# Attention's query tiles taken in the order 0, 2, 4, 6, 7, 5, 3, 1, in a fused attention and mixture-of-experts layer

### What does this kernel compute?

```python
def attention(x, w_attn, w_proj):              # x: (1, 1024, 256), normalised
    q, k, v = split(x @ w_attn)                # 16 heads of 16
    att = where(causal, q @ k.T / 4, -inf)
    return (softmax(att) @ v) @ w_proj

def ffn(x, norm_w, router_w, w1, w2, sg, su, sd):
    h = rmsnorm(x) * norm_w
    topk_w, ids = top_k(softmax(h @ router_w.T), 4)          # of 32 experts
    g, u = split(ragged_dot(h[tokens sorted by expert], w1))
    ys = ragged_dot(silu(g) * u, w2)
    routed = sum over the 4 experts of a token of topk_w * ys
    return x + routed + silu(h @ sg) * (h @ su) @ sd

x = x + attention(layernorm(x))
x = x + ffn(layernorm(x))
```

### What was edited?

Place i in the order now holds query tile ORDER[i]: 0, 2, 4, 6, 7, 5, 3, 1. Everything that was indexed by the tile as data (widths, masks, columns, the rows of x, h and the slots) goes by ORDER[i]; everything that counts (semaphores, steps, buffers) goes by the place i. The two 512-query halves of the stacked queries change places in memory. The prelude makes 12 units of row maxima as before, which are now the four of tile 0 and eight of the 16 of tile 2; the others are spread over steps 0 to 82 instead of 0 to 74. The chains of the tiles at places 1 to 4 have the wide spacing (before: tiles 3 to 5), the one at place 6 keeps a spacing of its own, and the others have the short one. The chain of a tile begins two steps behind its last unit, or four if it and the next are wide, and its last group of value sums is cut to match. The first half of the second-layer weights is loaded from step 80 (before: 32), and its two last quarters at steps 92 and 96 (before: 88 and 96). The shared expert does its upper half first, and the scatters of the tile at place 6 stand one step apart instead of two. The diff, without the shared expert's order and the places where an index i only becomes ORDER[i]:

```diff
 MAX_LEAD = 6
+ORDER = (0, 2, 4, 6, 7, 5, 3, 1)
+PLACE = tuple(ORDER.index(t) for t in range(TILES))
+WIDE = tuple(sum(t >= 4 for t in ORDER[:n]) for n in range(TILES))
+SHARED = (4, 5, 6, 7, 0, 1, 2, 3)
...
         first.append(len(units))
-        width = (i + 1) * P
+        width = (ORDER[i] + 1) * P
...
+    def settle(i):
+
+        return 4 if ORDER[i] >= 4 and ORDER[i + 1] >= 4 else 2
...
     for g, (i, of) in enumerate(GROUPS):
-        parts = 1 if g == len(GROUPS) - 1 else len(of)
+        parts = 1 if g == len(GROUPS) - 1 else settle(i) if i + 1 < TILES and of[-1] + 1 == B_FIRST[i + 1] else len(of)
         for n in range(parts):
-            j0, j1 = (i + 1) * n // parts, (i + 1) * (n + 1) // parts
+            tiles = ORDER[i] + 1
+            j0, j1 = tiles * n // parts, tiles * (n + 1) // parts
...
-    PRE = A_LAST[1] + 1
+    PRE = 12
...
     prelude += [("rows", a) for a in range(10, PRE)]
-    end_at = {2: 8, 3: 16, 4: 26, 5: 39, 6: 56, 7: 74}
+    end_at = {1: 2, 2: 10, 3: 26, 4: 42, 5: 56, 6: 70, 7: 82}
     begin = 0
-    for i in range(2, TILES):
+    for i in range(1, TILES):
         assert end_at[i] <= B_FIRST[i] - MAX_LEAD
-        todo = range(A_FIRST[i], A_LAST[i] + 1)
+        todo = range(max(PRE, A_FIRST[i]), A_LAST[i] + 1)
...
     for i in range(TILES):
-        s = B_FIRST[i + 1] + (2 if i < 4 else 4) if i + 1 < TILES else NB + 1
-
-        spread = 3 <= i < TILES - 1
+        s = B_FIRST[i + 1] + settle(i) if i + 1 < TILES else NB + 1
+
+        spread = 1 <= i < 5
         y, proj, norm, h, h_turn, logits, rank = (2, 4, 6, 8, 9, 11, 13) if spread else (1, 2, 3, 4, 4, 5, 7)
         if i == TILES - 2:
             y, proj, norm, h, h_turn, logits, rank = 1, 3, 4, 5, 6, 7, 9
...
         for k in range(TOPK):
-            pool_at[min(s + rank + 1 + k * (1 if i == TILES - 1 else 2), STEPS - 1)].append(("scatter", TOPK * i + k))
+            pool_at[min(s + rank + 1 + k * (1 if i >= TILES - 2 else 2), STEPS - 1)].append(("scatter", TOPK * i + k))
...
             s = B_FIRST[i] - MAX_LEAD + 1
-            if i >= 4:
+            if ORDER[i] >= 4:
...
             rows = slice(at, ROWS, PARTS)
-            dst = k_stack[rows, heads, cols] if keys else q_stack[rows, chunk, heads, :]
+            dst = k_stack[rows, heads, cols] if keys else q_stack[rows, CHUNKS - 1 - chunk, heads, :]
...
-            return q_stack[rows, i // PER_CHUNK, h, i % PER_CHUNK * P:(i % PER_CHUNK + 1) * P]
+            t = ORDER[i]
+            return q_stack[rows, CHUNKS - 1 - t // PER_CHUNK, h, t % PER_CHUNK * P:(t % PER_CHUNK + 1) * P]
...
-            sp.wait_ge(scored, B_FIRST[PER_CHUNK])
+            place_max(sp, 7)
+            sp.wait_ge(scored, B_FIRST[PLACE[3]])
             load_w2(0, EXPERTS // 2)
-            place_max(sp, 7)
-            for e in (EXPERTS // 2, 3 * EXPERTS // 4):
-                sp.wait_ge(scored, B_FIRST[TILES - 1] + e + EXPERTS // 4 - EXPERTS // 2)
+            for n, e in enumerate((EXPERTS // 2, 3 * EXPERTS // 4)):
+                sp.wait_ge(scored, B_FIRST[TILES - 1] + 4 * (n + 1))
...
             def turn_max(i):
-                if i >= 4:
-                    pe.wait_ge(max_joined, i - 3)
+                if ORDER[i] >= 4:
+                    pe.wait_ge(max_joined, WIDE[i] + 1)
...
```

More of the change, by code:

```diff
@@ L90, in prob_units @@
         first.append(len(units))
-        per = 2 if i < 4 else 1
+        per = 2 if ORDER[i] < 4 else 1
         for h in range(0, HEADS, per):
@@ L608, in mask @@
                 v = prob(u).rearrange("p (a q) -> p a q", a=2 if len(heads) == 2 else 1)
-                v = v[:, :, i * P:(i + 1) * P]
+                v = v[:, :, ORDER[i] * P:(ORDER[i] + 1) * P]
                 pool.affine_select(out=v, in_=v, compare_op=ALU.is_ge, fill=0.0, base=0,
@@ L620, in _ @@
                             pool.wait_ge(fronts_cleared, 16)
-                        pool.indirect_dma_start(xs_dram, bass.IndirectOffsetOnAxis(slot_i[:, i:i + 1], 0),
-                                                h_tok[:, i // TOPK, :], None).then_inc(scattered, 16)
+                        pool.indirect_dma_start(xs_dram, bass.IndirectOffsetOnAxis(slot_i[:, TOPK * ORDER[i // TOPK] + i % TOPK:TOPK * ORDER[i // TOPK] + i % TOPK + 1], 0),
+                                                h_tok[:, ORDER[i // TOPK], :], None).then_inc(scattered, 16)
                         continue
@@ L692, in score_rows @@
                 i, heads, k0, kw, part, diagonal = A_UNITS[a]
-                for chunk in range(i // PER_CHUNK + 1):
+                for chunk in range(ORDER[i] // PER_CHUNK + 1):
                     for half in range(heads[-1] // 8 + 1):
@@ L724, in score_keys @@
                 bank = 2 + 2 * (u % 2)
-                for jt in range(i + 1):
+                for jt in range(ORDER[i] + 1):
                     for n, h in enumerate(heads):
@@ L740, in sum_values @@
                 for jt in range(j0, j1):
-                    if jt == i:
+                    if jt == ORDER[i]:
                         pe.wait_ge(masked, of[-1] + 1)
@@ L747, in sum_values @@
                             last = pe.matmul(ps[c:c + VW, 6, (h // 4) * P:(h // 4 + 1) * P], v_ext[:, jt, h, :],
-                                             prob(u)[:, at:at + P], start=(jt == 0), stop=(jt == i))
-                if j1 == i + 1:
+                                             prob(u)[:, at:at + P], start=(jt == 0), stop=(jt == ORDER[i]))
+                if j1 == ORDER[i] + 1:
                     last.then_inc(summed, len(of))
@@ L771, in job @@
                     for c in range(DC):
-                        last = pe.transpose(ps[:, 7, c * P:(c + 1) * P], h_tok[:, i, c * P:(c + 1) * P], ident[:, :])
+                        last = pe.transpose(ps[:, 7, c * P:(c + 1) * P], h_tok[:, ORDER[i], c * P:(c + 1) * P], ident[:, :])
                 elif what == "logits":
                     for c in range(DC):
-                        last = pe.matmul(ps[:, 7, D:D + EXPERTS], h_feat[:, c, i * P:(i + 1) * P], router_feat[:, c, :],
+                        last = pe.matmul(ps[:, 7, D:D + EXPERTS], h_feat[:, c, ORDER[i] * P:(ORDER[i] + 1) * P], router_feat[:, c, :],
                                          start=(c == 0), stop=(c == DC - 1))
@@ L779, in job @@
                     pe.wait_ge(chosen_ready, i + 1)
-                    last = pe.matmul(ps[:, 7, 0:EXPERTS], before_b[:, :], chosen[:, i, :], start=True, stop=(i == 0))
+                    last = pe.matmul(ps[:, 7, 0:EXPERTS], before_b[:, :], chosen[:, ORDER[i], :], start=True, stop=(i == 0))
                     for t in range(i):
-                        last = pe.matmul(ps[:, 7, 0:EXPERTS], ones_b[:, :], chosen[:, t, :], start=False, stop=(t == i - 1))
+                        last = pe.matmul(ps[:, 7, 0:EXPERTS], ones_b[:, :], chosen[:, ORDER[t], :], start=False, stop=(t == i - 1))
                     if i == TILES - 1:
@@ L790, in up @@
             def up(n, half):
-                chunk, inner = n // 2, n % 2
+                chunk, inner = SHARED[2 * n] // PER_CHUNK, n % 2
                 if (n, half) == (0, 0):
@@ L803, in up, with shared_out @@
                     last.then_inc(shared_up, 1)
[L805 to L810, removed]
+            def shared_out(n):
+                t = SHARED[n]
+                if n % 4 == 0:
+                    pe.wait_ge(shared_ready, 2 * (n // 4) + 2)
+                if n >= 2:
+                    pe.wait_ge(shared_added, n - 1)
                 for c in range(2):
-                    last = pe.matmul(ps[:, (6, 4)[t % 2], 0:D], shared_act[:, c, t * P:(t + 1) * P],
+                    last = pe.matmul(ps[:, (6, 4)[n % 2], 0:D], shared_act[:, c, t * P:(t + 1) * P],
                                      sd_sb[:, c, :], start=(c == 0), stop=(c == 1))
@@ L977, in exp @@
                 if len(heads) == 2:
-                    n = (i + 1) * P
+                    n = (ORDER[i] + 1) * P
                     act.activation(prob(u).rearrange("p (a q) -> p a q", a=2)[:, :, 0:n],
@@ L990, in job @@
                         act.wait_ge(h_ready, i)
-                    act.activation(h_raw[:, :], x_sb[:, i, :], ACT.Identity, bias=shift2[:, i % 2, 1:2],
+                    act.activation(h_raw[:, :], x_sb[:, ORDER[i], :], ACT.Identity, bias=shift2[:, i % 2, 1:2],
                                    scale=rstd2[:, i % 2, 1:2]).then_inc(h_raw_ready, 1)
@@ L995, in job @@
                     act.wait_ge(h_raw_ready, i + 1)
-                    act.activation(base[:, i, :], x_sb[:, i, :], ACT.Identity, bias=shift2[:, i % 2, 0:1],
+                    act.activation(base[:, ORDER[i], :], x_sb[:, ORDER[i], :], ACT.Identity, bias=shift2[:, i % 2, 0:1],
                                    scale=scale_base[:, i % 2, :]).then_inc(base_ready, 1)
@@ L999, in job @@
                 act.wait_ge(misc_made, turn[what.replace("copy", "turn"), i] + 1)
-                dst = y_feat[:, :, :] if what == "y_copy" else h_feat[:, :, i * P:(i + 1) * P]
```

(37 more changed lines are left out.)

### Where does the old version spend its time?

How to read it: one execution, slowest core, us unless ns; L and a number is a source line. 1 busy time by engine, 2 the same in 40 slices (tenths; PEclk the granted TensorE clock), 3 DMA queues, 4 the chain that set the end, 5 groups by cost and what they waited for, 6 DMA issues and landing times.

```text
span 397.6 us, 8563 instructions
## 1 busy us (share of the span) xinstructions
PE 323.1 (81%) x3007; PEld 217.7 (55%) x3008; DVE 242.1 (61%) x637; ACT 159.5 (40%) x305; POOL 158.8 (40%) x258
## 2 busy tenths in 40 slices
PE   0758879898988979979989879779999999999300
PEld 0327544454645545546666635468878888888200
DVE  3323667876979788777522336975555555555377
ACT  1244333433554436465677552133333333333000
POOL 5242442324354415324335514025555555555400
PEclk9999977958999999999999998999999999999955
DMA  5074667932553121051004461123544555453295
GB/s 195 10 191 124 187 177 246 296 96 82 186 168 118 37 80 43 15 192 64 15 16 148 149 223 53 55 66 118 163 153 149 158 156 159 142 152 117 88 353 167
DMA packets 45327, 52.77 MB, mean 133 GB/s; under 512 B 4720, under 2 KB 41744, under 8 KB 45296
## 3 DMA queue, kind: packets, MB, share of 16 engines
q1 hardware_dynamic: 37952, 35.95, 30.0%
q0 software_dynamic: 4944, 13.51, 9.9%
q10 hardware_dynamic: 2400, 2.89, 2.0%
HBM read 28.08 MB, written 17.83 MB: 115 GB/s over the span
## 4 chain that ended last, share of the span: by engine, by line
PE 64%; DVE 19%; issue 4%; ACT 4%; DMA 4%; POOL 3%; SPq 1%; ACTq 0%; POOLq 0%; DVEq 0%
PE ps L906 14%; PE ps L747 8%; PE ps L703 7%; PE ps L917 7%; PE ps L728 5%; DVE row_max L1082 5%; DVE x_sb L1307 4%; PE ps L676 4%; PE ps L884 3%; PE ps L800 3%; PE ps L767 2%; DMA router_sb<-in_L_ffn_router_w 2%; PE ps L911 2%; DVE pos_onehot L1266 2%; PE ps L706 1%
## 5 line engine op out<-in xcount | busy, mean ns | idle before, releaser
L1082 DVE TENSOR_REDUCE row_max<-ps 128x1 f32<-128x512 f32 (+3 forms) x152 | 92.9, 654 | 16.5 <-PE ps L706 13.3
L645 POOL DMA_INDIRECT pair_dram<-ys_sb,row_i x63 | 60.6, 962 | 52.3 <-DVE ys_sb L1292 41.2
L703 PE MATMUL ps<-k_stack,q_stack 96*128 96x512 bf16 (+3 forms) x192 | 57.9, 355 | 11.4 <-DVE row_max L1082 10.4
L906 PE MATMUL ps<-w_sb,xs_feat 128*128 x252 | 66.2, 385 | 1.2 <-ACT xs_feat L1040 0.5
L906 PEld LDWEIGHTS ps<-w_sb,xs_feat 128*128 128x128 f32 x252 | 46.5, 190 | 12.3 <-issue 6.7
L728 PE MATMUL ps<-q_stack,k_stack 98*128 98x128 bf16 x576 | 50.6, 226 | 3.0 <-issue 1.8
L728 PEld LDWEIGHTS ps<-q_stack,k_stack 98*128 98x128 bf16 x576 | 37.7, 102 | 15.3 <-issue 9.2
L1034 ACT ACTIVATE silu_sb<-ps 128x128 f32<-128x128 f32 x63 | 17.5, 278 | 63.3 <-PE ps L906 63.3
L1275 DVE COPY act_feat<-ps 128x128 f32<-128x128 f32 x63 | 18.4, 292 | 37.8 <-PE ps L911 37.7
L621 POOL DMA_INDIRECT xs_dram<-h_tok,slot_i x32 | 32.2, 1008 | 16.0 <-DVE slot_i L1170 10.6
L917 PE MATMUL ps<-w_sb,act_feat 128*128 x126 | 37.8, 382 | 0.0
(11 more groups left out here) (159 smaller groups left out, 457.0 us busy)
## 6 DMA issues: line engine op xcount, KB each, us to landing
w_sb<-in_L_ffn_w SPq DMA_DIRECT2D x8, 1024.0 KB, 6.1
xs_tok<-xs_dram SPq DMA_DIRECT2D x63, 128.0 KB, 2.2
xs_dram<-zeros SPq DMA_DIRECT2D x1, 4096.0 KB, 14.8
gathered<-pair_dram SPq DMA_DIRECT2D x8, 512.0 KB, 7.3
q_stack<-parts SPq DMA_DIRECT2D x20, 128.0 KB, 2.4
k_stack<-parts SPq DMA_DIRECT2D x20, 128.0 KB, 2.5
w_sb<-in_L_ffn_w SPq DMA_DIRECT2D x1, 2048.0 KB, 8.5
w_sb<-in_L_ffn_w ACTq DMA_DIRECT2D x1, 2048.0 KB, 10.2
```

The source lines that it names most:

```text
L645: pool.indirect_dma_start(pair_dram, bass.IndirectOffsetOnAxis(row_i[:, b:b + 1], 0), ys_sb[:, b % RING, :], None).then_inc(ys_stored[b % ...
L703: last = pe.matmul(ps[:, a % 2, n * kw:(n + 1) * kw], query(slice(0, ROWS), i, h), k_stack[0:ROWS, h, k0:k0 + kw], start=True, stop=not di ...
L906: last = pe.matmul(ps[:, n % 2, 0:D], xs_feat[:, r, c, :], w1_sb[:, bass.ds(at + c * EXPERTS * D, D)], start=(c == 0), stop=(c == DC - 1))
L1082: dve.tensor_reduce(row_max[:, part, i, heads[0]:heads[-1] + 1], ps[:, a % 2, 0:len(heads) * kw].rearrange("p (h k) -> p h k", h=len(heads ...
```

### What were the times without the change?

| | |
|---|---|
| median of 3 runs | 399.49 us (399.01 to 400.3) |
| profiled execution: time, span | 399.4 us, 397.6 us |
| mean granted TensorE clock | 0.938 |
| busy: TensorE, its weight loads | 323.1 us (81%), 217.7 us (55%) |
| busy: VectorE, ScalarE, GpSimd | 242.1 us (61%), 159.5 us (40%), 158.8 us (40%) |
| row maxima on VectorE (L1082) | 152 instructions, 92.9 us, mean 654 ns |
| attention's second pass | about 54 to 226 us |
| expert blocks | about 264 to 372 us |

### What did the forecast say?

It took the kernel as bound by TensorE and VectorE in turn until about 226 us, and summed -5 - 2 + 3.5 + 1 = -2.5 us to 397.0 us, range 390.0 to 402.5.

### Did it help?

The kernel now needs 2.8% more time.

The kernel takes 413.51 us (median of 4 runs, 408.67 to 416.25) against 399.89 us before (median of 4 runs, 399.01 to 401.47). By the medians it is 13.6 us slower; the ratio is 1.0277, with an interval of 1.0210 to 1.0344. The run of 416.25 us was in a slower state of the chip, and the ratio leaves it out.

What follows compares the result with a forecast made beforehand.

Steps and rivals of the forecast that it cites:

- the largest term: Between 100 and 190 us, TensorE's weight loads for maxima wait 14.4 us for VectorE; a third gained by spreading maxima: -5 us.
- The premise: Until about 226 us: while row maxima are due, VectorE is over 8 of 10 us busy; afterwards 3.4 of 10 us.
- The short last unit: At attention's end: the last exponential (1.03 us) and value sums (1.99 us) become those of tile 1, estimated -2 us.
- The chain of tile 3 beside tile 1: At the end: tile 3's top-four and rank jobs queue before the last tile's, +3.5 us, plus +1 us for the gap.
- The gaps: At the end, beside tile 1: its six remaining steps give TensorE only some 6 us of work, +1 us.
- The strongest way to a slower time: Chains of tiles 5 and 3 stall TensorE fully, then a stretch at 0.69 of the clock: 403 us; slower given 0.30.

### Why was the prediction wrong?

The prediction was 397.0 us, 2.5 us faster; the kernel with the new order took 413.5 us against 399.9 us. Two steps of it failed: the largest term, a gain of 5 us from shorter waits for VectorE, did not come, and its sum has no term for TensorE's clock, which cost some 11 us.

The main cause of the slowdown is TensorE's clock. Between the first scores of attention's second pass and the expert blocks the new order takes 13.3 us more, of which TensorE is idle only 2.0 us more. For the other 11.2 us it is busy longer, and over the whole execution it is busy 11.7 us longer with the same 3007 matmuls: in that stretch it was busy at half clock (1.2 instead of 2.4 GHz) for 51.2 us instead of 27.0 us. With nothing changed but matmuls whose results nobody reads, put in front of four of its waits, the clock was full from 148 to 247 us, and the kernel took 407.0 us, although it had 7.2 us more of matmuls to do.

What brings most of the added half clock is a handful of waits at the joints between tiles, 1.3 to 2.0 us each. The new order makes four of them where the old one had two, of 1.03 and 0.93 us. Twice the first scores of a tile wait for that tile's maxima, because VectorE's copy of them stands behind an earlier tile's h (its normalised input to the experts) in its queue. Twice a narrow tile at the end has too little work: TensorE waits for tile 5's h, and for the last mask, which GpSimd makes behind the norm of tile 3. A fifth, of 1.4 us on row maxima, has its like in the old order, where no half clock follows. With the copy put first in its step the kernel took 406.6 us, and the clock stayed full from 95 to 211 us. With that, and unread matmuls before the two waits at the end, it took 403.2 us, 0.8% over the old order (0.51% to 1.05%). Half clock at the start of the second pass is longer too, 17 us instead of 10 us; every kernel with the new first half has it, and its cause stays open. It weighs little, since the next stretch is 10 us instead of 14 us.

Point by point:

- A third of the time that TensorE's weight loads wait for VectorE was to be gained by spreading the maxima, 5 us. This is the step that failed first: over the kernel that wait is 22.8 us after and 23.4 us before, and still 22.5 us where the clock had been restored over the middle; over all kernels run here, three orders among them, it is 22.4 to 24.5 us. The premise was read from one window, too: VectorE was busy 8.2 of 10 us at 150 to 160 us, but 7.2 of 10 us at 80 to 100 us. Some of its work did move to later steps (5.07 us busy in the window at 200 us, 3.37 us before), but the waits did not shrink with it. Why they stay was not tested. One possibility is that the two engines hand two PSUM banks to and fro for each unit of maxima, wherever it stands.
- The short last unit was to save 2 us. Its exponential and value sums did shrink, by 1.6 us, but the mask of the last unit waited on GpSimd behind the norm of tile 3's chain (the jobs from a finished tile's sums to its router ranks), and TensorE waited 2.0 us for it. From the start of the exponential to the end of the sums it took 3.5 us instead of 3.1 us.
- The chain of tile 3 beside tile 1 was to cost 3.5 us for its jobs and 1 us for gaps. The kind was right: the last tile's sums could be turned only when tile 3's logits had left the PSUM bank that all these jobs share, and from there to the last ranks it took 15.5 us instead of 13.2 us. Of these 2.3 us the clock is about 1.5 us, since with unread matmuls in front of the waits, and full clock, it took 14.0 us. The gaps were undersized: tiles 5 and 3 made two waits of 2.0 us, and the two stretches of half clock next to them (3.4 us each) came on top. An order with the same first half and wide tiles at the end took 407.2 us, so by that run the end is worth some 6 us; the rest lies ahead of it, where the sum had only a gain.
- The strongest way to a slower time was named rightly, a stall of TensorE followed by half clock, but priced as one stretch of the kind seen at 80 to 100 us, behind the chains of tiles 5 and 3, and 403 us. It came five times between 145 and 241 us, three of them before either chain began, and was longer than before at the end of the last chain. The profile before held the warning: VectorE's queue order already made TensorE wait 1.0 us for the maxima of the last tile, and the end of the last chain already had half clock at the end of a wait of 1.8 us.

### What carries over to other kernels?

When a change of order moves the joints between stages, look at each in-order queue for what a joint's critical job now stands behind; the balance of the engines' busy times did not show it here. A TensorE wait of one or two microseconds can cost more than itself, so price it with the stretch at half clock that may follow, and read a rise of busy time at an unchanged count of matmuls as the sign of it. Unread matmuls in front of a wait are a cheap test that tells the clock from the wait.

### What was not expected of the hardware?

- Half clock followed waits of 1.33 us (206.4 us) to 2.00 us (223.5 us), and, with wide tiles at the end, one of 1.03 us (180.2 us). In the kernel before waits of 1.40 us and 1.03 us were not followed by it. The length of a single wait does not decide it in these runs.
- Once at half clock, TensorE stayed there while it showed as busy throughout or nearly so: 13.60 of 13.60 us from 78.9 us on in the kernel before, and 15.73 of 17.10 us from 56.2 us on in the kernel after.
